# First chunk of a selective scan worked tile by tile ahead of the scans, and ScalarE's tables loaded by hand, on 8 cores

## The diff under test

The eight small vectors become slices of one tile `small`, loaded by one transfer of ScalarE's queue. The weights that the first steps need come next after x and have their own semaphore; the second chunk of x goes to another buffer without waiting. ScalarE writes the normalised rows for the features first, TensorE runs 24 warming transposes and then transposes tile by tile. VectorE convolves three tiles (1, 2, 3), TensorE one (0), and all later first-chunk steps are per tile: VectorE takes the relu, the adds and products of tiles 0 and 1, GpSimd those of tiles 2 and 3. GpSimd writes the selection after both chunks' deviations. ScalarE's table loads are written by hand: one set with exp and log, one with silu, one with exp for attention. Waits that count the changed semaphores are adapted. The scans and all later chunks do the same arithmetic.

```diff
+EXP_LN_SET = "natural_log_exp_and_others"
+SILU_SET = "silu_and_others"
+EXP_SET = "exp_and_others"
...
+WARM = 24
...
+        small = sb("small", [P, CT * (TAPS + NS + 3) + 3 * KT])
...
-        FIRST_ON_PE = CT // 2
+        FIRST_ON_PE = 1
...
         loads = [
-            (w_in[:, :, :], a["in_w"].rearrange("(k p) n -> p k n", p=P)),
-            (w_xp[:, :, :], a["xp_w"].rearrange("(k p) n -> p k n", p=P)),
-            (w_dt[DT_ROW:DT_ROW + R, :], a["dt_w"]),
+            (w_in[:, :, DI:], a["in_w"].rearrange("(k p) n -> p k n", p=P)[:, :, DI:]),
             (w_out[:, :, :], a["out_w"].rearrange("(k p) n -> p k n", p=P)),
             (w_kv[:, :, 0, :], a["Wk"].rearrange("(k p) n -> p k n", p=P)),
             (w_kv[:, :, 1, :], a["Wv"].rearrange("(k p) n -> p k n", p=P)),
-            (conv_w[:, :, :], a["conv_w"].rearrange("(c p) k -> p c k", p=P)),
-            (a_neg[:, :, :], a["log_A"].rearrange("(c p) s -> p c s", p=P)),
-            (conv_b[:, :], a["conv_b"]),
-            (dt_b[:, :], a["dt_b"]),
-            (d_skip[:, :], a["Dp"]),
-            (norm_g[:, :], a["norm_g"]),
-            (norm_b[:, :], a["norm_b"]),
-            (k_b[:, :], a["bk"]),
...
+        def tokens_in(c):
+
+            return srcc if c == 1 else xin
...
-                    if c:
+                    if c >= 2:
                         sp.wait_ge(normal[X0], TT * c)
                         sp.wait_ge(normal[XM], TT * c)
-                    sp.dma_start(xin[:, :, :], token_rows(a["x"], c)).then_inc(x_in, 16)
+                    sp.dma_start(tokens_in(c)[:, :, :], token_rows(a["x"], c)).then_inc(second_in if c == 1 else x_in, 16)
...
+            sp.dma_start(w_in[:, :, 0:DI], a["in_w"].rearrange("(k p) n -> p k n", p=P)[:, :, 0:DI]).then_inc(steps_in, 16)
+            sp.dma_start(w_xp[:, :, :], a["xp_w"].rearrange("(k p) n -> p k n", p=P)).then_inc(steps_in, 16)
+            sp.dma_start(w_dt[DT_ROW:DT_ROW + R, :], a["dt_w"]).then_inc(steps_in, 16)
+            load_x(1)
             for dst, src in loads:
                 sp.dma_start(dst, src).then_inc(weights_in, 16)
-            load_x(1)
...
-                nc.gpsimd.tensor_tensor(rstd[:, X0, :], var_eps[:, X0, :], half, ALU.pow).then_inc(rstd_ready[X0], 1)
                 nc.gpsimd.tensor_tensor(var_eps[:, XM, :], var_eps[:, X0, :], eps, ALU.mult).then_inc(var_shifted[XM], 1)
                 pool.wait_ge(var_shifted[XM], 2 * c + 1)
                 nc.gpsimd.tensor_tensor(var_eps[:, XM, :], var_eps[:, XM, :], var, ALU.add).then_inc(var_shifted[XM], 1)
                 nc.gpsimd.tensor_tensor(rstd[:, XM, :], var_eps[:, XM, :], half, ALU.pow).then_inc(rstd_ready[XM], 1)
                 pool.wait_ge(rstd_ready[XM], c + 1)
                 nc.gpsimd.tensor_tensor(shift[:, XM, :], shift[:, X0, :], rstd[:, XM, :], ALU.mult).then_inc(shift_ready[XM], 1)
+                nc.gpsimd.tensor_tensor(rstd[:, X0, :], var_eps[:, X0, :], half, ALU.pow).then_inc(rstd_ready[X0], 1)
...
             input_deviations(0)
+            pool.wait_ge(normal[XM], TT)
+            pool.wait_ge(normal[X0], TT)
+            input_deviations(1)
             set_selection()
-            input_deviations(1)
-            step_sizes(0, 0)
-            scaled_inputs(0, 0)
+            for n, j in enumerate(range(CT // 2, CT)):
+                pool.wait_ge(soft_ready, j + 1)
+                pool.wait_ge(relu_done, j + 1)
+                nc.gpsimd.tensor_tensor(delta[:, 0, j, :], delta[:, 0, j, :], soft[:, j, :], ALU.add).then_inc(delta_ready[1], 1)
+                pool.wait_ge(delta_ready[1], n + 1)
+                nc.gpsimd.tensor_tensor(dx[:, 0, j, :], delta[:, 0, j, :], xc[:, j, :], ALU.mult).then_inc(dx_ready[1], 1)
...
+            def first_positive(j):
+
+                dve.wait_ge(small_in, 16)
+                dve.wait_ge(abs_done, j + 1)
+                nc.vector.tensor_scalar(delta[:, 0, j, :], bank[:, j, :], dt_b[:, j:j + 1], 0.0, ALU.add, ALU.max).then_inc(relu_done, 1)
+
+            def first_steps(j):
+
+                dve.wait_ge(soft_ready, j + 1)
+                dve.wait_ge(relu_done, j + 1)
+                nc.vector.tensor_tensor(delta[:, 0, j, :], delta[:, 0, j, :], soft[:, j, :], ALU.add).then_inc(delta_ready[0], 1)
+                dve.wait_ge(delta_ready[0], j + 1)
+                nc.vector.tensor_tensor(dx[:, 0, j, :], delta[:, 0, j, :], xc[:, j, :], ALU.mult).then_inc(dx_ready[0], 1)
+
+            def first_input(j):
+
+                dve.wait_ge(rows_ps, 1)
+                dve.wait_ge(dx_ready[j // (CT // 2)], j % (CT // 2) + 1)
+                nc.vector.tensor_tensor(dBx[:, 0, j, :], bank[:, ROW, :], dx[:, 0, j, :], ALU.mult
+                                        ).then_inc(dBx_done if j == LAST else dBx_first, 1)
...
-                dve.wait_ge(dBx_done, u + 1)
+                if u or ct == LAST:
+                    dve.wait_ge(dBx_done, u + 1)
+                else:
+                    dve.wait_ge(dBx_first, ct + 1)
...
-            dve.wait_ge(weights_in, 16 * len(loads))
+            dve.wait_ge(small_in, 16)
...
             first_convolution()
             b_remainder(0)
+            first_positive(0)
+            first_positive(1)
             b_last(0)
...
-            last_inputs_delta(0)
-            last_inputs_scaled(0)
-            state_input(0)
-            for u in range(STATES):
+            first_steps(0)
+            first_input(0)
+            first_positive(2)
+            first_steps(1)
+            scan(0)
+            first_input(1)
+            first_positive(3)
+            scan(1)
+            first_input(2)
+            scan(2)
+            first_input(3)
+            scan(3)
+            state_input(1)
+            for u in range(1, STATES):
...
                 act.wait_ge(conv_ready, CT * c)
+                nc.scalar.preload_act_table_set(SILU_SET)
                 nc.scalar.activation(xc[:, :, :], xc[:, :, :], ACT.Silu).then_inc(xc_ready, 1)
+                nc.scalar.preload_act_table_set(EXP_LN_SET)
...
-                if c >= 2:
-                    act.wait_ge(rows_ps, NS * (c - 1))
-                nc.scalar.activation(b_parts[:, c % 2, :], bank[0:PART_ROWS, SIDE, :], ACT.Copy).then_inc(b_hi, 1)
+                def leading():
+                    if c >= 2:
+                        act.wait_ge(rows_ps, NS * (c - 1))
+                    nc.scalar.activation(b_parts[:, c % 2, :], bank[0:PART_ROWS, SIDE, :], ACT.Copy).then_inc(b_hi, 1)
+
                 if c:
+                    leading()
                     act.wait_ge(rows_stored, 16 * c)
                     act.wait_ge(dt_ps, CT * c)
                 nc.scalar.activation(xp[:, :], bank[:, SIDE, :], ACT.Copy).then_inc(xp_ready, 1)
+                if c == 0:
+                    leading()
...
-                nc.scalar.activation(delta[:, c % 2, j, :], bank[:, b, :], ACT.Relu, bias=dt_b[:, j:j + 1]).then_inc(relu_done, 1)
+                if c:
+                    nc.scalar.activation(delta[:, c % 2, j, :], bank[:, b, :], ACT.Relu, bias=dt_b[:, j:j + 1]).then_inc(relu_done, 1)
...
+            def first_softplus(j):
+
+                act.wait_ge(exp_done, j + 1)
+                nc.scalar.activation(soft[:, j, :], soft[:, j, :], ACT.Ln, bias=1.0).then_inc(soft_ready, 1)
...
+                nc.scalar.preload_act_table_set(SILU_SET)
                 nc.scalar.activation(zs[:, :, :], zs[:, :, :], ACT.Silu).then_inc(zs_ready, 1)
+                nc.scalar.preload_act_table_set(EXP_LN_SET)
...
+                if u == 0:
+                    act.wait_ge(delta_ready[ct // (CT // 2)], ct % (CT // 2) + 1)
+                elif s == 0 and ct in (0, CT // 2):
+                    act.wait_ge(delta_ready[ct // (CT // 2)], steps_done(c))
...
+            act.dma_start(small[:, :], a["small"]).then_inc(small_in, 16)
+            nc.scalar.preload_act_table_set(EXP_LN_SET)
+            act.wait_ge(small_in, 16)
+            nc.scalar.activation(a_neg[:, :, :], a_neg[:, :, :], ACT.Exp).then_inc(signs, 1)
+            normal_again(0)
             normal_input(0)
-            normal_again(0)
-            act.wait_ge(weights_in, 16 * len(loads))
-            nc.scalar.activation(a_neg[:, :, :], a_neg[:, :, :], ACT.Exp).then_inc(signs, 1)
             for k in range(KT):
-                feature_rows(0, k, first_bank(k))
+                feature_rows(0, k, k)
             act.wait_ge(diags, 1)
-            for j in range(CT):
-                conv_input(0, j, first_bank((KT + j) % CT))
-            normal_again(1)
-            for j in range(CT):
+            for n, j in enumerate(FIRST_ORDER):
+                conv_input(0, j, KT + n)
+                if n in (1, 2):
+                    normal_again(1, 2 * n - 2, 2 * n)
+            nc.scalar.preload_act_table_set(SILU_SET)
+            for j in FIRST_ORDER:
                 first_conv_output(j)
+            nc.scalar.preload_act_table_set(EXP_LN_SET)
+            state_inputs(0)
```

(140 more changed lines are left out.)

21 lines of the change are left out of this document (9 added, 12 removed).

## The program it belongs to

```python
T, D, DI, N, R, TAPS = 4096, 256, 512, 16, 16, 4
x = x + layernorm(mamba(layernorm(x)))
x = x + layernorm(attention_and_experts(layernorm(x)))

def mamba(x):                        # cut from the reference
    xn = layernorm(x) * norm_g + norm_b
    x_ssm, z = split(xn @ in_proj_w.T)
    conv = sum(pad(x_ssm)[k:k + T] * conv_w[:, k] for k in range(4)) + conv_b
    x_ssm = silu(conv)
    dt, B, C = split(x_ssm @ x_proj_w.T)                 # 16, 16, 16
    delta = softplus(dt @ dt_proj_w.T + dt_proj_b)
    h[t] = exp(delta[t] * A) * h[t-1] + delta[t] * x_ssm[t] * B[t]   # A = -exp(log_A), 16 states
    y[t] = sum_n h[t, n] * C[t, n] + x_ssm[t] * Dp
    return (y * silu(z)) @ out_proj_w.T + x
```

## The kernel as it stood

| | us |
|---|---|
| time, median of 3 runs | 1704.66 (1703.37 to 1720.29) |
| profiled execution, its own time | 1702.64 |
| its span, slowest core (1688.5 to 1700.9 over the cores) | 1700.9 |
| busy: VectorE, TensorE, ScalarE, GpSimd | 1358.8, 1295.8, 1014.4, 871.9 |
| granted TensorE clock, mean of that core | 0.841 |

### Profiler output for the unedited kernel

How to read it: one execution, slowest core, us unless ns; L and a number is a source line. 1 busy time by engine, 2 the same in 40 slices (tenths; PEclk the granted TensorE clock), 3 DMA queues, 4 the chain that set the end, 5 groups by cost and what they waited for, 6 DMA issues and landing times. The chain is left out here.

```text
span 1700.9 us, 22931 instructions; the slowest of 8 cores (1688.5 to 1700.9 us)
## 1 busy us (share of the span) xinstructions
PE 1295.8 (76%) x8380; PEld 504.4 (30%) x8380; DVE 1358.8 (80%) x1706; ACT 1014.4 (60%) x1731; POOL 871.9 (51%) x435
## 2 busy tenths in 40 slices
PE   5467676886777767767767447468989999996996
PEld 2122232332322322322322113212323333323665
DVE  3698998998998998998998997276978888861213
ACT  3667567667668668668668445205757777773220
POOL 3477787887887887888878886130010000000000
PEclk9596796786996996987987658758999999997998
DMA  3131232231231242232231322299232122100000
GB/s 82 46 90 42 62 89 64 75 106 64 75 106 65 75 106 82 67 95 83 78 98 56 108 79 75 86 185 254 39 53 38 19 38 38 20 1 1 1 0 12
DMA packets 72639, 117.08 MB, mean 69 GB/s; under 512 B 9272, under 2 KB 49600, under 8 KB 70992
## 3 DMA queue, kind: packets, MB, share of 16 engines
q1 hardware_dynamic: 70224, 112.48, 25.1%
q10 hardware_dynamic: 1728, 1.57, 0.7%
q0 software_dynamic: 576, 1.57, 0.4%
HBM read 94.89 MB, written 20.71 MB: 68 GB/s over the span
## 5 line engine op out<-in xcount | busy, mean ns | idle before, releaser
L632 DVE TENSOR_TENSOR_SCAN mamba_hs<-m_bank,mamba_carry,mamba_dBx 128x512 f32<-128x512 f32 x512 | 621.3, 1261 | 24.5 <-issue 22.8
L509 POOL TENSOR_TENSOR mamba_hc<-mamba_hs,mamba_c_rows 128x2048 f32<-128x2048 f32 x127 | 587.4, 4625 | 94.4 <-DVE mamba_hs L632 59.0
L878 ACT ACTIVATE m_bank<-mamba_delta,mamba_a_neg 128x512 f32<-128x512 f32 x512 | 353.2, 691 | 283.2 <-DVE mamba_hs L632 280.8
L1480 ACT ACTIVATE attention_probs<-attention_bank 128x512 f32<-128x512 f32 x512 | 268.4, 603 | 150.8 <-PE attention_bank L1569 146.7
L618 DVE TENSOR_TENSOR mamba_dBx<-m_bank,mamba_dx 128x1536 f32<-128x1536 f32 (+1 forms) x128 | 247.3, 1932 | 21.5 <-PE m_bank L1113 21.4
L1135 PE MATMUL m_bank<-mamba_hc,mamba_ident 32*32 32x512 f32 x4096 | 177.6, 726 | 77.4 <-POOL mamba_hc L509 74.2
L1578 PE MATMUL attention_bank<-attention_kst,attention_qst 96*128 96x512 bf16 x512 | 206.0, 406 | 21.4 <-DMA attention_kst<-k_scratch 17.1
L1569 PE MATMUL attention_bank<-attention_qst,attention_kst 99*128 99x512 bf16 x512 | 194.5, 388 | 16.0 <-DMA attention_kst<-k_scratch 8.1
L1439 POOL COPY attention_vh<-attention_vtok 128x512 f32<-128x512 f32 x16 | 9.7, 612 | 365.9 <-PE attention_bank L1592 335.8
L1509 DVE TENSOR_REDUCE attention_mx<-attention_bank 128x1 f32<-128x512 f32 x256 | 160.5, 683 | 35.9 <-PE attention_bank L1578 32.0
L1509 DVE TENSOR_REDUCE attention_mx_early<-attention_bank 128x1 f32<-128x512 f32 x256 | 163.1, 683 | 17.7 <-PE attention_bank L1578 14.2
(11 more groups left out here) (194 smaller groups left out, 1581.6 us busy)
## 6 DMA issues: line engine op xcount, KB each, us to landing
mamba_c_rows<-rows_scratch SPq DMA_DIRECT2D x64, 512.0 KB, 4.0
mamba_b_rows<-rows_scratch SPq DMA_DIRECT2D x80, 256.0 KB, 5.2
attention_kst<-k_scratch SPq DMA_DIRECT2D x96, 128.0 KB, 5.0
k_scratch<-mamba_k_parts SPq DMA_DIRECT2D x48, 128.0 KB, 5.6
mamba_xin<-in_x SPq DMA_DIRECT2D x8, 512.0 KB, 7.1
src_scratch<-mamba_srcc SPq DMA_DIRECT2D x8, 512.0 KB, 2.9
v_scratch<-mamba_xn SPq DMA_DIRECT2D x8, 512.0 KB, 5.7
attention_vtok<-v_scratch SPq DMA_DIRECT2D x1, 4096.0 KB, 39.7
```

The source lines that it names most:

```text
L509: nc.gpsimd.tensor_tensor(hc[:, u % 2, :, :], hs[:, u % 2, :, :], c_rows[:, n % C_SLOTS, u % C_GROUP:u % C_GROUP + 1, :].broadcast_to((P, ...
L632: nc.vector.tensor_tensor_scan(hs[:, u % 2, ct, :], bank[:, DA_BANKS[n % 2], :], dBx[:, u % 2, ct, :], carry[:, u % NS, ct:ct + 1], ALU.mu ...
L878: nc.scalar.activation(bank[:, DA_BANKS[n % 2], :], delta[:, c % 2, ct, :], ACT.Exp, scale=a_neg[:, ct, s:s + 1]).then_inc(dA_ready, 1)
L1480: nc.scalar.activation(probs[:, n // 2 % NP, n % 2, :], bank[:, SCORES + n % RING, :], ACT.Exp, scale=float(HD) ** -0.5).then_inc(exp_done, 1)
```

## Expected

VectorE was taken to bound the scans, with one chain ahead of the first scan. From 1704.7 us, 22 off for the front, 2 back as allowance and 1 off for later chunks gave 1684 us, range 1678 to 1693.

## On the chip

The kernel now needs 1.3% less time.

| | before, us | after, us |
|---|---|---|
| median of all runs of the comparison (10 each) | 1705.45 | 1689.58 |
| fastest run | 1703.00 | 1682.45 |
| profiled execution, its own time | 1702.64 | 1682.81 |
| its span, slowest core | 1700.9 | 1681.1 |

The ratio of after to before is 0.987, with a 95% interval from 0.983 to 0.991; on the 1704.66 us of before that is 1682.5 us. (The medians hold runs in which a die ran at a lower clock; the ratio leaves those out.)

The account below looks back on a forecast made before the run.

Parts of the forecast that it names:

- the front: Everything ahead of the second state's scans: these start near 50.0 us against 72.1 before, 22 us gained.
- the later chunks: Seven later chunks: two table loads of 1.28 us go, but VectorE's add barely gains; about 1 us in all.
- the allowance: In the front: 2 us taken off the gain for GpSimd writing the selection during the convolution and for the clock.
- The step behind xp: From xp to the first scan: 11 us tile by tile instead of 22, so the first scan starts near 40.6.
- the second state's start: Scans of the second state: held by the later tiles' logs and adds, they start near 50.0 us.
- the way to xp: From the start to xp: state inputs reach it near 29.3 us instead of 43.30, 14 us gained.
- VectorE's convolution of three tiles: First chunk: three tiles at 0.49 + 2.33 us each, 8.5 us in all, from about 17.5.
- The first tile's four passes: VectorE's first convolved tile ahead of xp: priced like each tile at 0.49 + 2.33 us.
- The matmuls: Input matmuls in the front: can start near 15 us instead of 18.66.
- the higher clock: Input matmuls: run at the higher clock if the warming transposes hold it; four cold-to-warm tiles took 9.74 us.
- The forecast's way to a slower kernel: Later chunks: moved coincidences (row waits, shared port) cost each 3 us, ending at 1708 us; chance of slower 0.04.

## Afterwards

### Why the total was right though two of its terms were not

The forecast was 1684 us (1678 to 1693), and the time is 1682.5 by the ratio of 0.987. It had two main terms, and each missed, in opposite directions: the front gave 7.1 us less than forecast and the later chunks 7.4 us more. That the sum came out right is luck. The moments below are medians over the eight cores of a trace.

**The main cause of the gain.** The change took 21.3 us off the start of the last scan, 12.9 ahead of the scans and 8.4 behind. 10.4 of the 22.9 us between xp (the matrix product that gives dt, B and C) and the first scan went away, since abs, exp, log, adds and products run tile by tile with no table load between them: 12.5 us are left. 5.4 us were gained up to xp. The first state itself then takes 2.9 us more, since its tiles still wait for their logs: 12.9 us in front. The other 8.4 us come from the scans behind, 7.8 of them from chunks 2 to 7. The tables loaded by hand alone, put into the kernel before, took 3.3 us off the front and 7.2 us off the scans, so about 10.5 of the 21.3 us are the one set with both exp and log. The rest, 9.6 us of it in the front, is read from the traces; working tile by tile was not tried without the other changes.

**Front: 20 us forecast after the allowance, 12.9 measured.** The step behind xp was nearly right: 11.3 us by the forecast's moments, 12.5 measured; so was the second state's start 9.4 us after the first scan (9.3). The step that failed is the way to xp, put at 29.3 us and measured at 37.7. VectorE's convolution of three tiles was priced at 8.5 us from 17.5 and ended at 33.9, no earlier than the two tiles of before (33.5). Two things made it late:

- The first tile's four passes were priced at 2.8 us, from a stretch in which GpSimd was nearly idle. They took 7.8, since GpSimd wrote the selection (a memset and three affine selects) at the same time; the allowance for that and the clock together was 2 us. With the selection written first of all, the passes took 2.85 us on every core and the first scan started 2.6 us earlier, although the deviations then waited and the matmuls started 2.0 us later.
- The tile started at 20.6 and not at 17.5. The matmuls started 1.4 us later than forecast; ScalarE read the transposed rows only 1.4 us after TensorE had finished them (median), as it wrote the other normalised rows first. That order was not changed in any run. And in the matmuls the granted clock stood at 0.50, the lower of its two levels (1.2 GHz), for 3 to 6 us on six of eight cores, behind 2.7 to 3.0 us in which TensorE was idle between the transposes and the matmuls. On the other two cores it stayed at 1.00 over a gap just as long, and the matmuls took 7.1 us. The forecast reckoned with the higher clock if the warming held it. Without the warming the matmuls took 9.3 us instead of 8.6, and with transposes right up to them 7.1 on all eight cores, so the gap is what lets the clock fall, though not on every core. But then the first scan did not start earlier, as on seven cores VectorE's first tile still ended with GpSimd's write.

The Trainium skill, "SBUF — State Buffer", "Who interferes with whom", says that a VectorE instruction with two SBUF inputs contends with a GpSimd one that reads SBUF and not with one that only writes it, that tensor_scalar can contend too in a two-port mode, and that the loser is blocked and not slowed in proportion. The traces agree: beside the affine selects tensor_scalar went from 0.48 to 2.06 us and the three fused passes from 2.33 to 5.57 or 7.20, one blocked pass being 2.37 us instead of 0.75. On the one core where transposes up to the matmuls brought the first tile ahead of the affine selects, two fused passes ran beside the memset, which only writes, at 0.75 us each. The scans, whose decay comes from PSUM, stayed at 1.26 us beside GpSimd's products.

**Later chunks: 1 us forecast, 8.4 measured.** The forecast saw that VectorE reached its add of delta and log just as the log ended, and concluded that two loads less were worth nothing there. That left out the other engine. GpSimd adds the other half of the channels at the same time; both adds read two SBUF inputs. The rows of the kernel before, core 1, second chunk:

```profile
292.16 2.01 ACT L817 ACTIVATE mamba_soft<-mamba_soft 128x1024 f32<-128x1024 f32 x2
...
293.30 2.36 POOL L446 TENSOR_TENSOR mamba_delta<-mamba_delta,mamba_soft 128x1024 f32<-128x1024 f32 x1 [5.44 <-ACT mamba_soft L817]
...
294.30 2.44 DVE L600 TENSOR_TENSOR mamba_delta<-mamba_delta,mamba_soft 128x1024 f32<-128x1024 f32 x1
```

VectorE's add began at 294.30 and ended at 296.74, 1.1 us after GpSimd's ended (295.66); where it starts after GpSimd's has ended, the same add takes 1.20 us. In the changed kernel no load stands ahead of the logs, GpSimd's add ran 277.77 to 280.13 and VectorE's 279.72 to 281.21, 1.49 us. In chunks 2 to 7 the add fell from 2.33 to 2.56 us to 1.2 to 1.7 on all eight cores. In every one of these 48 cases of the kernel before (six chunks on eight cores), VectorE's add ended 1.08 or 1.09 us after GpSimd's, whether it had started 0.9 or 1.1 us behind it: it seems to wait for the other to end and then to do its work. One table load put back ahead of the logs restored the long add and the old length of the scans, 974.0 us against 974.3 before; the same load behind the logs left the short add and 967.2 us, 1.3 more than in the changed kernel. So ScalarE had the time for the load, and nearly all of the cost came from its place.

**Slower by coincidence.** The forecast's way to a slower kernel, 3 us lost in each later chunk through moved coincidences, did not happen: in the later chunks the collision of the two adds is real, but the change moved it the other way.

Left open: what the single load of the small vectors, the third tile on VectorE and the tile-by-tile order behind xp are worth by themselves. None was tried alone.

### To carry to other kernels

When one engine waits for nothing and yet an instruction takes twice its time alone, look at what runs beside it: VectorE and GpSimd with SBUF operands block each other, and such a collision can be won or lost by moving a third engine's instruction by a microsecond. Price an instruction from a row in which the same neighbour is busy as will be after the change, and ask of every piece of GpSimd work (a mask, a memset) if it can be written while nobody waits. A table load has a price by its place: seven loads of 1.28 us ahead of the logs that other engines waited for cost 8.1 us, and the same seven behind them 1.3.

### What the runs showed of the hardware

- A table load took 1283 ns, and the log started at its end (load 290.87 to 292.15, log at 292.16). The Trainium skill, "ScalarE: Activation LUTs", "What ACT_TABLE_LOAD costs", gives about 2.66 us for a switch with its drain. The trace does not agree: in the kernel before, a load began 0.02 us after the instruction ahead of it and was followed 0.01 us after its end (medians over the eight cores), and leaving out the three loads between xp and the first scan, two of which stood in the chain, was worth 3.3 us in all. The Trainium skill, "ScalarE: Activation LUTs", "Table sets: the hidden batching unit", says that one set has both exp and log, so that the pair needs one load. Here that set took the loads of the whole kernel from 49 to 34.
- The speed that a burst of small transposes gave was lost on most cores. On core 1 of the changed kernel they took 0.22 us each up to about 14.1 us and 0.13 behind it, TensorE was idle from 15.2 to 17.9, and the granted clock was 0.53 from 19 to 21 us while TensorE was fully busy again. With transposes up to the matmuls these ran at 1.00 on all eight cores.
- The clock column did not show the speed at the start of the trace: it gave 1.00 from 9 to 15 us, while the first 24 transposes took 0.22 us each and the next eight 0.13.
- VectorE's blocked time is recorded as a longer instruction, not as idle time: a fused pass of 128x512 read 2.37 us beside an affine select and 0.75 otherwise.
